# Adaptive-LayerNorm layer: the keys' projection ahead of the decays', three small loads on ScalarE's queue, fewer unread matmuls before the experts

## The chip, the cores and the metric

The kernel runs on the eight cores of one Trainium2 chip. Each core computes one of the eight sequences from start to end; nothing is exchanged between cores. The metric is device microseconds of the slowest core, and a time is the median of several runs. A core has five engines with instruction queues of their own: PE (TensorE, matrix products into PSUM), DVE (VectorE), ACT (ScalarE), POOL (GpSimd) and SP (SyncE, which only issues transfers here). They meet at semaphores only, and each works through its own list in the order in which it is written.

## The reference

For each sequence of 256 tokens with 256 features, a vector c gives six modulation vectors, `silu(c) @ wmod`: shift, scale and gate for an attention part and the same for an experts part. What is computed is

```
h = layernorm(x) * (1 + ca) + sa
x = x + ga * attention(h)         # gated delta rule: 16 key heads, 32 value heads, a scan over 256 tokens
h = layernorm(x) * (1 + cb) + sb
x = x + gb * experts(h)           # 16 experts, the best 2 of 4 groups, then the best 4 experts, plus a shared one
```

Inside attention, q, k, v and z are projections of h; q, k and v go through a causal convolution with 4 taps. Two further small projections of h give beta and the decay: `dt = softplus(h @ W_a + dt_bias)`, `decay = exp(-dt * exp(A_log))`. The scan over tokens is done in closed form by triangular inverses of 128x128 blocks.

## The kernel before, in words

The attention part handles the 16 heads as 8 units of two heads, n = 0 to 7, in a software pipeline over PE, ACT, DVE and POOL. The order on each engine is one list written out by hand at the end of that engine's block. A unit's weights come by a transfer issued by SP. Weights and activations of the large projections are split into a high and a low part (ACT rounds the high part, POOL or DVE subtracts to get the low part), and each projection is a sum of three products.

The head of the program, before the pipeline is filled, goes so:

- SP issues, in order, c (`cT`), the shift's columns of wmod (`wmod[:, 0]`), the identity, the scale's columns (`wmod[:, 1]`), the key columns of unit 0's weights (L311), `alog`, `dtb`, `wab`, and the rest of unit 0's weights (L306 to L315). ACT issues only x (L1111).
- DVE takes the moments of x and writes the normalised x, `xn` (L1748 and `standardise`, L102). ACT takes silu of c (L1114).
- PE runs ten `keep_busy` matmuls (L363). These multiply zeros, and nobody reads what they write; they stand in the list so that PE has matmuls to run while it waits. Then `modulate_first(0)` and `(1)` (L373): eight products with one column each that make the shift (0) and the scale (1). Then `turn_x` (L382) transposes `xn`, five more unread matmuls follow, `project_decays` (L390) makes the inputs of dt and beta from `hT`, and `project(0, "k", 0)` and `(0, "k", 1)` (L403, L404, L408) make unit 0's keys out of `hh` and `hl`, the two parts of `hT`. Thirteen unread matmuls stand before the queries' projection.
- ACT takes exp of `alog` (`rate`, L1117), rounds the keys' weights (`first_high_part("k")`, L1076) and writes `hh` (L1125) from the transposed `xn` with scale and shift. POOL then subtracts the low part of the keys' weights (L1376). DVE finishes the rate (L1655), keeps scale and shift (L1663, L1659) and writes `hT` and `hl` (`take_h`, L1673, L1677).
- ACT goes on with `take_softplus` (L1081 to L1086), which waits for `project_decays`, and after it, in its list, with `last_tap(0, "k")` (L979), which waits for the keys. The DVE convolution of the keys (L1513) and all of unit 0 wait for that tap.

The experts part is a second block; all engines meet before it. PE runs 14 unread matmuls (`keep_busy`, L2192), waits for the second layer norm's `xn`, transposes it (L2199), runs 7 unread matmuls, and starts the `up` products of 25 tiles of inner features (three shared, 22 routed), each 12 matmuls of 256 columns (L2155, L2156, L2161). After `up(0)` it makes the router's logits (L2207). While DVE ranks groups and experts (L2373 to L2406, up to `comb`), PE goes on with `up(1)` and so on. ACT takes silu of each tile (`gate`, L2249) and rounds the weights of a later tile; DVE multiplies (`half_gate`, L2338). There are four PSUM banks for `up`, so `up(s)` waits for `half_gate(s - 4)`. `half_gate(0)` to `(3)` stand among the ranking's steps in DVE's list, and `half_gate(4)` and later ones behind the last of them. After `up(BACK)` PE waits for `comb`, transposes it (L2222), and ACT and DVE cut it in three parts by turns (L2284, L2412, L2287, L2415, L2290, L2291), each of ACT's steps behind the silu and the rounding of tiles BACK, BACK + 1 and BACK + 2. `weigh` (L2169) spreads the parts after `up(11)`, and from there PE alternates `up`, `weigh` and `down`.

Of the kernel before, what the change touches and what calls it, by code (L numbers as in the profile page):

```python
# [112 lines left out]
def attention_phase(nc, k, ins):  # L113
# [6 lines left out]
    with ExitStack() as ctx:  # L120
# [63 lines left out]
        wmod = On[:].rearrange("p (w h a) n -> p w h (a n)", w=2, h=KH)  # L184
# [113 lines left out]
        @block.sync  # L298
        def _(sp):
            def load(n):  # L300
                sp.dma_start(of(W, n)[:], ins["wh"][n]).then_inc(of(w_loaded, n), 16)

            def load_wo(n):
                sp.dma_start(of(WO, n)[:].rearrange("p b v n -> p (b v n)"), ins["wo"][n]).then_inc(of(wo_loaded, n), 16)

            sp.dma_start(cT[:], ins["cT"]).then_inc(c_in, 16)  # L306
            for w in (0, 1):
                sp.dma_start(wmod[:, w], ins["wmod"][w]).then_inc(wmod_in[w], 16)
                if w == 0:
                    sp.dma_start(k.ident[:], ins["ident"]).then_inc(ident_in, 16)  # L310
            sp.dma_start(W[0][:, 0:FIRST_COLS], ins["wh"][0, :, 0:FIRST_COLS]).then_inc(keys_in, 16)  # L311
            sp.dma_start(k.alog[:], ins["alog"]).then_inc(alog_in, 16)
            sp.dma_start(k.dtb[:], ins["dtb"]).then_inc(ab_in, 16)
            sp.dma_start(k.wab[:], ins["wab"]).then_inc(ab_in, 16)
            sp.dma_start(W[0][:, FIRST_COLS:], ins["wh"][0, :, FIRST_COLS:]).then_inc(w_loaded[0], 16)  # L315
            sp.dma_start(k.dsel[:], ins["dsel"]).then_inc(dsel_in, 16)
            for dst, name in ((k.m1, "m1"), (k.mlev, "mlev"), (k.ident16, "ident16")):
                sp.dma_start(dst[:], ins[name]).then_inc(masks_in, 16)
            for b in LEVELS[:3]:
                sp.dma_start(N[b][:].rearrange("p q n -> p (q n)"), ins["ident8"]).then_inc(low_levels_in, 16)  # L320
            load(1)
            for b in LEVELS[3:]:
                sp.dma_start(N[b][:].rearrange("p q n -> p (q n)"), ins["ident8"]).then_inc(high_levels_in, 16)
            for n in (0, 1):
                load_wo(n)
            sp.dma_start(k.nw[:], ins["nw"]).then_inc(nw_in, 16)
            for dst, name in ((k.gate, "gate"), (k.low, "low"), (k.low4, "low4")):
                sp.dma_start(dst[:], ins[name]).then_inc(late_in, 16)
            for n in range(2, UNITS + 2):
                if n < UNITS:  # L330
                    for step in PROJECTIONS:
                        wait_emptied(sp, step, n - 2)
                    load(n)
                if n == UNITS + 1:
                    wait_emptied(sp, "KS", UNITS - 3)
                    wait_emptied(sp, "Ot0", UNITS - 3)
                    wait_emptied(sp, "Ot1", UNITS - 3)
                    sp.dma_start(k.wmod_rest, ins["wmod_rest"]).then_inc(k.wmod_rest_in, 16)
                if n >= UNITS:

                    for step in PROJECTIONS:
                        wait_emptied(sp, step, n - 2)
                    for r in range((n - UNITS) * F_PER_W, (n - UNITS + 1) * F_PER_W):
                        sp.dma_start(k.F[r], ins["fw"][r]).then_inc(k.f_early[n - UNITS], 16)
                if n == UNITS:
                    sp.dma_start(k.Ft[:], ins["fwt"]).then_inc(k.tail_loaded, 16)
                    sp.dma_start(k.F2t[:], ins["w2t"]).then_inc(k.tail_loaded, 16)
                    sp.dma_start(k.esel[:], ins["esel"]).then_inc(k.tail_loaded, 16)
                if n >= 4:
                    for c in range(CHUNKS):  # L350
                        sp.wait_ge(projected[c], n - 3)
                    load_wo(n - 2)
            for s in (0, 1):
                sp.wait_ge(w_loaded[s], 16 * (UNITS // 2))
                sp.wait_ge(wo_loaded[s], 16 * (UNITS // 2))
            sp.wait_ge(late_in, 48)

        @block.tensor
        def _(pe):
            def keep_busy(times, step="res1_0", n=0):  # L360
                wait_free(pe, step, n)
                for _ in range(times):
                    pe.matmul(bank(step), zeros[:], zeros[:].unsqueeze(1).broadcast_to([P, 4, P]),  # L363
                              start=True, stop=True)

            def modulate_first(w):

                if w == 0:
                    pe.wait_ge(c_silu, 1)
                pe.wait_ge(wmod_in[w], 16)  # L370
                for f in range(KH):
                    for h in range(KH):
                        last = pe.matmul(ps_mod[w][:, f:f + 1], wmod[:, w, h, f * P:(f + 1) * P], k.scT[:, h:h + 1],  # L373
                                         start=(h == 0), stop=(h == KH - 1))
                last.then_inc(mod_ready, 1)

            def turn_x():
                pe.wait_ge(ident_in, 16)
                pe.wait_ge(xn_done, 1)
                for f in range(KH):  # L380
                    for j in range(CHUNKS):
                        last = pe.transpose(x_turned[f][:, j * P:(j + 1) * P], ln1.xn[:, j, f * P:(f + 1) * P],  # L382
                                            k.ident[:])
                    last.then_inc(x_in_banks, 1)

            def project_decays():
                pe.wait_ge(ab_in, 32)
                pe.wait_ge(h_done, KH)
                for h in range(KH):
                    last = pe.matmul(ab, k.wab[:, h, :], k.hT[:, h, :], start=(h == 0), stop=(h == KH - 1))  # L390
                last.then_inc(ab_projected, 1)

            def project(n, step, b):

                s, which = SPLIT[step]
                out = bank(step)[:, b * T:(b + 1) * T]
                if b == 0:
                    pe.wait_ge(low_done[s], 2 * n + which + 1)
                    wait_free(pe, step, n)
                if (n, step, b) == (0, "k", 0):  # L400
                    pe.wait_ge(hh_done, KH)
                for h in range(KH):
                    pe.matmul(out, Wh[s][:, b, h, :], k.hh[:, h, :], start=(h == 0), stop=False)  # L403
                    pe.matmul(out, Wl[s][:, b, h, :], k.hh[:, h, :], start=False, stop=False)  # L404
                if (n, step, b) == (0, "k", 0):
                    pe.wait_ge(hl_done, 1)
                for h in range(KH):
                    last = pe.matmul(out, Wh[s][:, b, h, :], k.hl[:, h, :], start=False, stop=(h == KH - 1))  # L408
                if b == PER_UNIT - 1:
                    fills(last, step)  # L410
# [171 lines left out]
            pe.wait_ge(zeroed, 1)  # L582
            keep_busy(10)
            modulate_first(0)
            modulate_first(1)
            turn_x()
            keep_busy(5, "k", 0)
            project_decays()
            project(0, "k", 0)
            project(0, "k", 1)  # L590
            keep_busy(13, "q", 0)
            project(0, "q", 0)
            project(0, "q", 1)
# [366 lines left out]
        def _(act):  # L960
# [148 lines left out]
                act.preload_act_table_set(SILU_SET)  # L1109

            act.dma_start(k.x[:], ins["x"]).then_inc(x_in, 16)  # L1111
            act.preload_act_table_set(SILU_SET)
            act.wait_ge(c_in, 16)
            act.activation(k.scT[:], cT[:], ACT.Silu).then_inc(c_silu, 1)  # L1114
            act.preload_act_table_set(EXP_LN_SET)
            act.wait_ge(alog_in, 16)
            act.activation(rate[:], k.alog[:], ACT.Exp).then_inc(rate_read, 1)  # L1117
            first_high_part("k")
            act.wait_ge(shift_kept, 1)
            act.wait_ge(scale_kept, 1)  # L1120
            for f in range(KH):
# [381 lines left out]
        def _(dve):  # L1503
# [243 lines left out]
            for j in range(CHUNKS):  # L1747
                dve.bn_stats(ln1.stats[:, j, :], k.x[:, j, :]).then_inc(stats_done, 1)  # L1748
            ln1.standardise(dve, k, stats_done, moments_done, var_done, rstd_done, xn_done)
            keep_rate()  # L1750
            keep_scale()
            keep_shift()
            take_h()
            time_steps()
            convolve(0, "k", 1)
            accumulate_decays()
# [271 lines left out]
def experts_phase(nc, k, ins, out):  # L2028
# [7 lines left out]

    ALU, ACT, AX, fp32, fp32r, bf16 = k.ALU, k.ACT, k.AX, k.fp32, k.fp32r, k.bf16
    per = EXPERTS // GROUPS
    UP_BANKS, HALVES, SPLITS, SCALED, AHEAD, BACK = 4, 12, 4, 4, 11, 7
    with ExitStack() as ctx:  # L2040
        def sb(nm, shape, dt=fp32):
            return ctx.enter_context(nc.sbuf_tensor(nm, shape, dt))
# [95 lines left out]
        def _(pe):  # L2138
# [53 lines left out]
                    pe.matmul(ps[:, 3, :], k.ident16[:], k.N[LEVELS[-1]][:, 0:4, :].rearrange("p q n -> p (q n)"),  # L2192
                              start=True, stop=True)

            keep_busy(14)
            pe.wait_ge(xn_done, 1)
            for f in range(KH):
                for j in range(CHUNKS):
# [9 lines left out]
                                         k.gate[:, h, :], start=(h == 0), stop=(h == KH - 1))  # L2208
                last.then_inc(logits_done, 1)

            keep_busy(7)
            pe.wait_ge(hh_done, KH)
            for s in range(AHEAD):
                up(s)
# [363 lines left out]
```

## Time and profile before

| | |
|---|---|
| median of the runs | 373.57 us |
| lowest run | 373.21 us |
| the profiled execution | 373.77 us |
| its span on the slowest core, core 3 | 371.9 us |
| spans of the eight cores | 369.5 to 371.9 us |
| busy PE / DVE / ACT / POOL on core 3 | 95% / 80% / 70% / 56% |

The profiled execution takes 1.9 us more than its longest span, the time around the program's first and last instruction. Its page is of core 3. Times in the views are microseconds from the start of that core's span. A row of the order-of-time view has the start, the duration, the engine, the line, the operation, the tile written and the tiles read, the shape, how many instructions are merged, and in brackets the idle time before and what ended it. Ends of matmuls are modelled, so differences between starts are the better measure on PE. The granted clock is a share of TensorE's 2.4 GHz: 1.00 is that level, 0.50 is 1.2 GHz. A core's record of the clock can lack its first change, and then reads 1.00 up to the next.

### The profile page before, as it was taken

How to read it: one execution, taken by the hardware profiler on the slowest of the kernel's cores; microseconds unless marked ns; L12 is line 12 of the kernel's file. 1: busy time of each engine (PE TensorE's matmuls, PEld its weight loads, DVE VectorE, ACT ScalarE, POOL GpSimd, SP SyncE). 2: the span in 40 equal slices, each digit the busy share in tenths (PEclk: the TensorE clock that was granted, in tenths of full speed). 3: DMA queues.
4: the chain of work that ended last, by engine and by line, in shares of the span. 5: the costliest groups of instructions: out<-in, count | busy, mean ns of one | idle time of the engine just before them, and what ended most of it. 6: DMA issues, size and time to landing. Idle time of an engine off the chain costs nothing. (4 is left out here: it accounts for less than half of the span.)

```text
span 371.9 us, 9278 instructions; the slowest of 8 cores (369.5 to 371.9 us)
## 1 busy us (share of the span) xinstructions
PE 355.1 (95%) x3424; PEld 312.4 (84%) x3424; DVE 298.1 (80%) x625; ACT 259.6 (70%) x702; POOL 208.4 (56%) x186
## 2 busy tenths in 40 slices
PE   6988899998999999999999999999999999999995
PEld 3555768888989999999999999999878758899994
DVE  3398989989997997998799799787746367969975
ACT  2572777797788978887887797869764426397563
POOL 0148566547637855683674594376031226499974
PEclk9699999999999999999999999999999999999998
DMA  7980040220040060032015005400641029900000
GB/s 171 314 275 1 4 170 2 81 94 4 3 171 2 2 229 4 2 110 119 2 50 182 2 2 132 157 2 3 193 150 56 2 41 290 334 18 0 2 3 28
DMA packets 9548, 31.63 MB, mean 85 GB/s; under 512 B 2016, under 2 KB 2752, under 8 KB 8352
## 3 DMA queue, kind: packets, MB, share of 16 engines
q1 hardware_dynamic: 9216, 30.52, 26.0%
q8 instruction: 28, 0.46, 0.5%
q10 hardware_dynamic: 288, 0.52, 0.4%
q14 instruction: 16, 0.13, 0.1%
HBM read 30.78 MB, written 0.26 MB: 83 GB/s over the span
## 5 line engine op out<-in xcount | busy, mean ns | idle before, releaser
L1376 POOL TENSOR_TENSOR Wl<-W,Wh 128x512 fp32r<-128x512 f32 x48 | 61.6, 1292 | 69.7 <-ACT Wh L973 53.6
L1028 ACT ACTIVATE XZ<-ps 128x512 f16<-128x512 f32 x80 | 46.3, 605 | 15.6 <-PE ps L480 15.4
L403 PE MATMUL ps<-hh,Wh 128*128 128x256 f32 x192 | 54.7, 307 | 1.7 <-DVE PT L1563 0.6
L1384 POOL TENSOR_TENSOR U<-Araw,ident 128x512 f16<-128x512 f32 (+1 forms) x32 | 41.5, 1305 | 22.9 <-DVE Araw L1555 22.8
L404 PE MATMUL ps<-hh,Wl 128*128 128x256 f32 x192 | 49.9, 282 | 0.0
L1582 DVE TENSOR_TENSOR N<-ps,mlev 128x256 f16<-128x256 f32 x96 | 37.8, 415 | 7.4 <-PE ps L467 7.2
L1513 DVE SCALAR_TENSOR_TENSOR rawv<-ps,W,rawv 128x255 f32<-128x255 f32 (+2 forms) x96 | 41.6, 474 | 0.8
L403 PEld LDWEIGHTS ps<-hh,Wh 128*128 128x128 f32 x192 | 36.3, 189 | 5.1 <-issue 3.5
L408 PE MATMUL ps<-hl,Wh 128*128 128x256 f32 x192 | 38.5, 282 | 0.0
L1036 ACT ACTIVATE Y<-ps 128x512 f32<-128x512 f32 x48 | 28.8, 600 | 11.7 <-PE ps L498 9.9
L404 PEld LDWEIGHTS ps<-hh,Wl 128*128 128x128 f32 x192 | 36.6, 190 | 0.0
L1398 POOL TENSOR_TENSOR oscale<-omean,half 128x4 f32<-128x4 f32 x16 | 16.4, 1024 | 32.7 <-ACT omean L1068 32.7
L453 PE MATMUL ps<-Y,U 128*128 128x128 f32 x256 | 34.2, 276 | 0.2 <-issue 0.2
L546 PE MATMUL ps<-WO,gated 128*128 128x256 f32 x128 | 33.3, 384 | 0.0
L453 PEld LDWEIGHTS ps<-Y,U 128*128 128x128 f32 x256 | 32.0, 191 | 1.2 <-issue 0.6
L408 PEld LDWEIGHTS ps<-hl,Wh 128*128 128x128 f32 x192 | 29.7, 190 | 0.0
L973 ACT ACTIVATE Wh<-W 128x512 fp32r<-128x512 f32 x45 | 28.2, 635 | 0.0
L467 PEld LDWEIGHTS ps<-XZ,U 128*128 128x128 f16 x384 | 19.7, 97 | 7.5 <-issue 4.0
L2155 PE MATMUL ps_ffn<-hh,Fh 128*128 128x256 f32 x96 | 26.0, 292 | 0.0
L480 PE MATMUL ps<-XZ,N 128*128 128x64 f16 x384 | 25.6, 193 | 0.0
L2156 PE MATMUL ps_ffn<-hh,Fl 128*128 128x256 f32 x96 | 25.0, 281 | 0.0
L546 PEld LDWEIGHTS ps<-WO,gated 128*128 128x128 f32 x128 | 22.6, 190 | 2.3
(221 smaller groups left out, 1020.6 us busy)
## 6 DMA issues: line engine op xcount, KB each, us to landing
W<-in_wh SPq DMA_DIRECT2D x7, 1552.0 KB, 8.0
F_rest<-in_fw SPq DMA_DIRECT2D x16, 384.0 KB, 11.0
WO<-in_wo SPq DMA_DIRECT2D x8, 512.0 KB, 4.1
W<-in_fw SPq DMA_DIRECT2D x8, 384.0 KB, 6.1
N<-in_ident SPq DMA_DIRECT2D x6, 256.0 KB, 9.6
W<-in_wh SPq DMA_DIRECT2D x1, 1280.0 KB, 9.5
late<-in_wmod_rest SPq DMA_DIRECT2D x1, 1024.0 KB, 6.8
On<-in_wmod SPq DMA_DIRECT2D x2, 256.0 KB, 5.5
```

The costliest lines, as they stand in the source:

```text
L403: pe.matmul(out, Wh[s][:, b, h, :], k.hh[:, h, :], start=(h == 0), stop=False)
L404: pe.matmul(out, Wl[s][:, b, h, :], k.hh[:, h, :], start=False, stop=False)
L408: last = pe.matmul(out, Wh[s][:, b, h, :], k.hl[:, h, :], start=False, stop=(h == KH - 1))
L453: last = pe.matmul(bank(step)[:, q * P:(q + 1) * P], left(q), right(q), start=True, stop=True)
L546: last = pe.matmul(yacc[:, c, :] if n < UNITS - 1 else y_last[c], gated[:, c, q * P:(q + 1) * P], of(WO, n)[:, b, v, :], start=(n == UNITS ...
L973: act.activation(Wh[s][:], projection_weights(n, step), ACT.Copy).then_inc(high_done[s], 1)
L1028: ins = act.activation(both, bank(step).rearrange("p (w j b) -> p w j b", w=2, b=b), ACT.Copy)
L1036: empties(act.activation(Y[:, 4 * c:4 * c + 4, :].rearrange("p q n -> p (q n)"), bank(step), ACT.Copy), step)
L1376: pool.tensor_tensor(Wl[s][:], projection_weights(n, step), Wh[s][:].bitcast(fp32), ALU.subtract) \
L1384: pool.tensor_tensor(out[:, 4 * c:4 * c + 4, :], Araw[:, c].rearrange("p b v t -> p (b v) t"), k.ident[:].unsqueeze(1).broadcast_to([P, 4, ...
L1513: last = dve.scalar_tensor_tensor(out[:, b, back:T], src[:, b, 0:T - back], tap(n, step, back, b), out[:, b, back:T], ALU.mult, ALU.add)
L1582: empties(dve.tensor_tensor(half(N[b][:], b, g, 0), columns(bank(step)[:, 0:256], b), mask, ALU.mult), step)
```

## The change

At the head, the scale's columns of wmod, `alog` and `dtb` leave SP's list and are issued by ACT: the first right behind x, the two others behind ACT's first table load. On PE, `turn_x` moves ahead of `modulate_first(1)`, with one unread matmul on either side; three unread matmuls instead of five stand before the keys' projection; and `project_decays` moves behind it. On ACT the keys' weights are rounded ahead of the exp of `alog`. On DVE the shift is kept before the scale, and the rate is finished behind `take_h`. In the experts part the two groups of unread matmuls go from 14 to 9 and from 7 to 5, and BACK goes from 7 to 8.

```diff
@@ attention, sync @@
             sp.dma_start(cT[:], ins["cT"]).then_inc(c_in, 16)
-            for w in (0, 1):
-                sp.dma_start(wmod[:, w], ins["wmod"][w]).then_inc(wmod_in[w], 16)
-                if w == 0:
-                    sp.dma_start(k.ident[:], ins["ident"]).then_inc(ident_in, 16)
+            sp.dma_start(wmod[:, 0], ins["wmod"][0]).then_inc(wmod_in[0], 16)
+            sp.dma_start(k.ident[:], ins["ident"]).then_inc(ident_in, 16)
             sp.dma_start(W[0][:, 0:FIRST_COLS], ins["wh"][0, :, 0:FIRST_COLS]).then_inc(keys_in, 16)
-            sp.dma_start(k.alog[:], ins["alog"]).then_inc(alog_in, 16)
-            sp.dma_start(k.dtb[:], ins["dtb"]).then_inc(ab_in, 16)
             sp.dma_start(k.wab[:], ins["wab"]).then_inc(ab_in, 16)
@@ attention, tensor @@
             keep_busy(10)
             modulate_first(0)
+            keep_busy(1, "k", 0)
+            turn_x()
+            keep_busy(1, "k", 0)
             modulate_first(1)
-            turn_x()
-            keep_busy(5, "k", 0)
-            project_decays()
+            keep_busy(3, "k", 0)
             project(0, "k", 0)
             project(0, "k", 1)
+            project_decays()
             keep_busy(13, "q", 0)
@@ attention, scalar @@
             act.dma_start(k.x[:], ins["x"]).then_inc(x_in, 16)
+            act.dma_start(wmod[:, 1], ins["wmod"][1]).then_inc(wmod_in[1], 16)
             act.preload_act_table_set(SILU_SET)
+            act.dma_start(k.alog[:], ins["alog"]).then_inc(alog_in, 16)
+            act.dma_start(k.dtb[:], ins["dtb"]).then_inc(ab_in, 16)
             act.wait_ge(c_in, 16)
             act.activation(k.scT[:], cT[:], ACT.Silu).then_inc(c_silu, 1)
             act.preload_act_table_set(EXP_LN_SET)
+            first_high_part("k")
             act.wait_ge(alog_in, 16)
             act.activation(rate[:], k.alog[:], ACT.Exp).then_inc(rate_read, 1)
-            first_high_part("k")
@@ attention, vector @@
+            keep_shift()
+            keep_scale()
+            take_h()
             keep_rate()
-            keep_scale()
-            keep_shift()
-            take_h()
@@ experts @@
-    UP_BANKS, HALVES, SPLITS, SCALED, AHEAD, BACK = 4, 12, 4, 4, 11, 7
+    UP_BANKS, HALVES, SPLITS, SCALED, AHEAD, BACK = 4, 12, 4, 4, 11, 8
@@ experts, tensor @@
-            keep_busy(14)
+            keep_busy(9)
             pe.wait_ge(xn_done, 1)
...
-            keep_busy(7)
+            keep_busy(5)
             pe.wait_ge(hh_done, KH)
```

## Rows read from the trace of the kernel before

**Rows 1.** The cores' view: span and mean granted clock of three cores.

```profile
core 1: 369.5 us, clock 0.993
...
core 3: 371.9 us, clock 0.988
...
core 6: 370.9 us, clock 0.997
```

**Rows 2.** Order of time, ACT, the keys' last tap: cores 1, 3 and 6.

```profile
14.79 0.84 ACT L979 ACTIVATE rawk<-ps,W 128x256 f32<-128x256 f32 x2
...
17.12 0.84 ACT L979 ACTIVATE rawk<-ps,W 128x256 f32<-128x256 f32 x2
...
15.92 0.84 ACT L979 ACTIVATE rawk<-ps,W 128x256 f32<-128x256 f32 x2
```

**Rows 3.** Order of time, PE of core 3, the head.

```profile
6.01 1.02 PE L373 MATMUL ps<-scT,On 128*128 128x1 f32 x8 [0.81 <-DMA On<-in_wmod]
8.53 1.87 PE L373 MATMUL ps<-scT,On 128*128 128x1 f32 x8 [1.50 <-DMA On<-in_wmod]
10.26 1.09 PE L382 MATMUL ps<-ident,DQS 128*128 128x128 f32 x4
...
13.42 1.88 PE L390 MATMUL ps<-hT,wab 128*64 128x256 f32 x4
15.23 0.38 PE L403 MATMUL ps<-hh,Wh 128*128 128x256 f32 x1
...
16.76 2.98 PE L363 MATMUL ps<-zeros 128*128 128x512 f16 x13
```

**Rows 4.** Core 3 by windows: PE busy, granted clock, DMA share, GB/s.

```profile
8.20:8.40 0.20, 0.00 (x0) 0.62 0.97 223
...
15.00:15.20 0.20, 0.20 (x1) 0.81 1.15 400
```

**Rows 5.** Order of time, PE of core 6, the same stretch.

```profile
5.23 1.71 PE L373 MATMUL ps<-scT,On 128*128 128x1 f32 x8
7.34 1.87 PE L373 MATMUL ps<-scT,On 128*128 128x1 f32 x8 [0.40 <-DMA On<-in_wmod]
9.07 1.09 PE L382 MATMUL ps<-ident,DQS 128*128 128x128 f32 x4
9.96 2.34 PE L363 MATMUL ps<-zeros 128*128 128x512 f16 x5
12.23 1.87 PE L390 MATMUL ps<-hT,wab 128*64 128x256 f32 x4
14.02 0.39 PE L403 MATMUL ps<-hh,Wh 128*128 128x256 f32 x1
```

**Rows 6.** Order of time: ACT of core 1, then POOL and SP of core 3.

```profile
9.36 1.18 ACT L1125 ACTIVATE hh<-ps,modT 128x256 fp32r<-128x256 f32 x2
...
10.33 1.26 POOL L1376 TENSOR_TENSOR Wl<-W,Wh 128x512 fp32r<-128x512 f32 x1 [3.99 <-ACT Wh L1076]
...
2.58 0.43 SPq L311 DMA_DIRECT2D W<-in_wh  x1
```

**Rows 7.** Core 3 by windows, all engines: busy time of each, granted clock, DMA share, GB/s.

```profile
4.00:4.50 0.50, 0.50 (x3) 0.22 (x2) 0.12 (x1) 0.40 (x2) 0.00 (x0) 1.00 0.11 4
```

**Rows 8.** Order of time, core 3, the experts: PE, DVE and ACT.

```profile
303.06 3.18 PE L2192 MATMUL ps_ffn<-N,ident 128*128 128x512 f16 x14 [0.65 <-PEq L120]
...
304.32 0.73 DVE L102 TENSOR_SCALAR ln_xn<-x,ln_moments,ln_rstd 128x256 f32<-128x256 f32 x2 [0.81 <-POOL ln_rstd L91]
...
324.63 0.39 PE L2222 MATMUL ps_ffn<-ident,comb 128*16 128x128 f32 x2 [0.60 <-DVE comb L2406]
...
324.50 0.74 DVE L2338 TENSOR_TENSOR half<-silu,ps_ffn 128x256 f32<-128x256 f32 x2
...
329.57 0.41 ACT L2291 ACTIVATE csplit<-comb_rows 16x256 bf16<-16x256 f32 x1
...
330.89 0.28 PE L2169 MATMUL ps_ffn<-csplit,esel 96*128 96x256 bf16 x1
```

## The prediction, made before the result was known

> **What bounds the kernel now.** I began with the cores' view, because the time is that of the slowest of eight cores which all do the same work. Core 3 needs 371.9 us, core 6 370.9 and core 1 369.5 [rows 1]. Next I looked for the point at which they part: the last tap of the keys on ACT, behind which all of unit 0 queues, starts at 17.12, 15.92 and 14.79 us [rows 2]. Span less tap is 354.8, 355.0 and 354.7. So from that tap on every core takes the same time within 0.3 us, and what a core loses or gains ahead of it arrives whole at the end. The profiled execution took 373.77 us, 1.9 more than core 3's span and 0.2 more than the median of 373.57; my sum is against 373.77.
>
> Then PE's order of time in the head. On core 3 PE waits for the scale's columns until 8.53, transposes from 10.26, then runs five unread matmuls, the decays from 13.42 and the keys from 15.23 to 16.76 [rows 3]. ACT's softplus must follow the decays, and the tap follows the softplus: tap less end of decays is 17.12 - 15.23 = 1.89 us. So **the end of the decays is the gate**, not the keys.
>
> The clock decides the prices there. On core 3 it fell from 2.4 to 1.2 GHz between 8.2 and 8.4 us, after PE had run little but one-column matmuls and waits since 6.0, and came back between 15.0 and 15.2, after transposes, unread matmuls and decays had run without a gap from 10.26 [rows 4, 3]. Core 6 has no such record, but its five unread matmuls take (12.23 - 9.96) / 5 = 0.45 us each [rows 5], against 2.98 / 13 = 0.23 on core 3 after 16.76 [rows 3]: it ran at 1.2 GHz too, and already its first one-column matmuls took 1.71 us against 1.02 on core 3, so it was low from the start. I call such a core **cold**. On the three cores the decays ran low and the keys high, because five unread matmuls and the decays stood ahead of the keys.
>
> **The change part by part.**
>
> *Transfers.* SP loses three issues of 0.43 us [rows 6], one of them ahead of the keys' weights, which so come 0.4 us earlier, and all later loads 1.3 us earlier; no engine waits for those. The scale's columns are issued right behind x. In core 3 the DMA engines carry 4 GB/s from 4.0 to 4.5 [rows 7], so there is room for them, and I expect them at 6.5 to 7.6 instead of 8.53. PE gets to them at about 8 to 9, so they are off the path. ACT pays three issues; silu of c may slip by half a microsecond, and the ten unread matmuls cover it. By the Trainium skill's page DMA: Bandwidth & Descriptors, section Issuing engines are not separate DMA queues, transfers issued by different engines share the same 16 DMA engines and interleave, and only the time on the issuing sequencer is saved. By that rule shift and scale would slow each other down and the shift would land later; the idle half microsecond shows that the engines are not always full, so the trace agrees in part.
>
> From the rows alone: the shift came at 6.01 on core 3 and at or before 5.23 on core 6 [rows 3, 5], so on a cold core it may come 0 to 0.8 later, hardly earlier. I take 0, because 5.23 is that core's own row; the other end is rival 4.
>
> *Rate behind the keys' weights, shift before scale.* Short instructions, off the path: `hh` waits for the scale. Before, the keys' low part was ready at 10.33 + 1.26 = 11.59 [rows 6], held up by `alog` and the rate; 0.4 for the issue and some 0.3 for the rate make it about 10.9. This binds only if the clock stays up.
>
> *PE's new order, on a cold core*, with core 6's prices as differences of starts [rows 5]: eight one-column matmuls 9.07 - 7.34 = 1.73, transposes 0.89, an unread matmul 0.45, decays 1.79. From 5.23: shift 1.73, unread 0.45, transposes 0.89, unread 0.45, scale 1.73, which ends at 10.5. DVE keeps the scale, which no row here shows; one of the two 128x256 steps in 0.73 [rows 8] bounds it at 0.37, and I take 0.3 with the semaphores. ACT writes `hh` in 1.18 [rows 6]: the keys start at 11.95. The three unread matmuls (1.35) lie beside that. The keys take 16.76 - 15.23 = 1.53 at 2.4 GHz [rows 3]. At 1.2 GHz no row shows them; the bounds are 1.53 (no effect) and 3.06 (twice, as the unread matmuls: 0.45 to 0.23), and I take 3.0, since the unread matmuls are the nearest and they double. Decays: 1.79 low, half of that high. Low throughout: 11.95 + 3.0 + 1.79 = 16.74, tap at 16.74 + 1.89 = **18.6**. Against core 3's 17.12 this is +1.5 us. If the clock is back when the keys start: 11.95 + 1.53 + 0.9 + 1.89 = 16.3, or -0.8. With the shift 0.8 late and all low: 19.4, or +2.3.
>
> *A core like core 3*, whose clock is up at first and falls at 8.3: shift 6.01 to 7.03, transposes, scale until about 9.2 to 9.5, keys from 10.7 to 11.0, tap at 17.4 to 17.7 when keys and decays run low. It no longer sets the time; the cold core does.
>
> *Why low.* Before, the gapless run of wide matmuls ahead of the keys was 14.02 - 9.07 = 5.0 us on core 6 [rows 5]. Now it is 1.35 us of unread matmuls behind a run of one-column ones, and then the keys. The work that brought the clock back stands behind the keys now, or is gone.
>
> *Experts.* Nine unread matmuls take 9/14 of 3.18 = 2.04 us and end at 305.1; `xn` is written at 304.32 + 0.73 = 305.05 [rows 8], so the transposes start 1.0 to 1.1 us earlier, and `hh`, `hl`, logits and ranking follow. The two dropped from the second group were beside `hh`. Take -1.0.
>
> BACK = 8 costs. PE waited 0.60 us for `comb` before its transposes at 324.63 [rows 8]. Now it is to do `up(8)` first, but `up(8)` needs `half_gate(4)`, which stands behind `comb` in DVE's list and ends near 324.9 [rows 8]. So nothing fills that wait; `up(8)` starts 0.3 us later than the transposes did, and these come one `up` later, 12 matmuls of the keys' kind and so about 1.5 us. The split of `comb`, ready at 329.57 + 0.41 = 329.98, would be ready up to 1.8 later, at 331.8, where PE before came to it at 330.89 [rows 8]. PE is full from there to the end. The cost is +0.3 (PE's own wait) to +0.9 (the split late by all of it); I take +0.6. Experts: -1.0 + 0.6 = -0.4, bounds -0.8 and 0.
>
> **Sum.** 373.77 + 1.5 - 0.4 = 374.9 us; own range 373.9 to 376.2.
>
> **The rivals.**
>
> 1. *The clock is back by the keys.* On a cold core the scale's matmuls, the three unread ones and the first keys do what transposes, unread matmuls and decays did. For it: on core 3 the clock came back in the middle of such work. Against: that work had lasted from 10.26 to 15.1 there, and the keys now come after less of it. The slowest tap would be 16.3 on a cold core: 373.77 - 0.8 - 0.4 = 372.6 us, range 372.1 to 373.9 when it comes back between the keys' first and last matmul.
> 2. *The other side, clearly faster: the clock never falls, and no core is cold.* The unread matmul on either side of the transposes and the earlier scale keep it up. Then on core 3 the scale ends at about 9, the keys' low part at 10.9 becomes the wait, the keys end at 12.4, the decays at 13.3 and the tap comes at 15.2: -1.9 and -0.4, 371.5 us. It decides at one place: the granted clock at the first matmul of the keys on the slowest core. Against: core 6 was low before any line that changes, in the ten unread matmuls that stay.
> 3. *Slower by more.* The second, shorter cover at the experts lets the clock fall there. A low stretch like core 3's, 15.1 - 8.3 = 6.8 us [rows 4], at half speed where PE is full costs 3.4 us: 378.3 us. Against: the gaps that open are some 0.3 us, less than the 0.60 at `comb`, which left no mark.
> 4. *The shift lands late.* Scale and shift share the DMA engines, and the shift comes at 6.01 as on core 3 while the core is cold: tap at 19.4, 373.77 + 2.3 - 0.4 = 375.7 us. For it: the shift is ready hardly before 5.23 on core 6, and 256 KB more are in flight. Against: the half microsecond of idle DMA engines [rows 7]. The Trainium skill's page on DMA named above speaks for it.
> 5. *The change doesn't do what it says*: taps as before, and the experts' gain eaten by BACK: 373.8 us.
>
> **How the numbers follow.** Forecast 0.50, rival 1 0.20, rival 2 0.15, rival 3 0.03, rival 4 0.08, rival 5 0.04. The likeliest gives 374.9. The range is 371.9 to 376.2: it holds the forecast's own, rivals 1, 4 and 5 and the slower edge of rival 2. Two per cent is 7.5 us, about what a measurement of this kernel can tell from no change; every case lies inside it, and only something unseen doesn't: faster 0.02, same 0.95, slower 0.03. The sign is another matter: slower than before by some amount 0.61, faster 0.35.
>
> **What would show it.** In the cores' view after, span less tap should again be one number, 0.4 us below before. PE's order of time should show 12 matmuls of the keys at about 0.24 us apart on the slowest core, decays at 0.45, and the tap at 18 to 19; matmuls 0.12 apart there would make rival 1 or 2 right. At the experts the transposes should start 1.0 us sooner after the meeting point than before, PE should wait for a `half` and not for `comb` before `up(8)`, and `weigh` should come 0.3 to 0.9 us later when counted from the logits. I'd be wrong if the slowest core's tap came before 17.

## The result, and the profile after

The changed kernel takes 376.48 us where the kernel before takes 373.44: a ratio of 1.0079, 95% interval 1.0067 to 1.0091. It is slower by 3.0 us; the prediction said 1.1 us, and 376.48 lies 0.28 above its range. The profiled execution took 376.2 us. Executions in which one die fell to a lower granted clock and took some per cent longer (395.19 us in one of four of the kernel before) are left out of every ratio.

The cores' view of the changed kernel, the core with the shortest span and the slowest:

```profile
core 0: 372.5 us, clock 0.989
...
core 7: 374.4 us, clock 1.000
```

Order of time on ACT of core 7, the slowest core, from `hh` to the keys' last tap (start, duration, engine, line, operation, tiles, shape; in brackets the idle time ahead and who ended it):

```profile
13.02 1.26 ACT L1126 ACTIVATE hh<-ps,modT 128x256 fp32r<-128x256 f32 x2 [2.19 <-issue]
18.12 0.47 ACT L1079 ACTIVATE gated<-ps,dtb 32x256 f32<-32x256 f32 x1 [3.84 <-PE ps L386]
...
19.90 0.84 ACT L977 ACTIVATE rawk<-ps,W 128x256 f32<-128x256 f32 x2
```

The slowest tap has gone from 17.12 [rows 2] to 19.90, by 2.8 us. Span less tap is 374.4 - 19.90 = 354.5 here and 354.5 or 354.6 on all eight cores, where it was 354.7 to 355.0. So the whole loss lies ahead of the tap, and what comes behind it gained 0.3. The experts have next to no part in that gain: from their first unread matmul to the end of the span the eight cores take 68.8 to 68.9 us here and 68.8 to 69.1 before. The gain lies between the tap and the experts, 285.6 to 285.7 us instead of 285.8 to 286.1.

Order of time on PE of the same core, which answers to [rows 3, 5]:

```profile
0.99 4.45 PE L359 MATMUL ps<-zeros 128*128 128x512 f16 x10 [0.99 <-DVE zeros L1739]
7.67 1.84 PE L369 MATMUL ps<-scT,On 128*128 128x1 f32 x8 [2.23 <-DMA On<-in_wmod]
9.37 0.59 PE L359 MATMUL ps<-zeros 128*128 128x512 f16 x1
9.75 1.06 PE L378 MATMUL ps<-ident,DQS 128*128 128x128 f32 x4
10.60 0.63 PE L359 MATMUL ps<-zeros 128*128 128x512 f16 x1
11.03 1.71 PE L369 MATMUL ps<-scT,On 128*128 128x1 f32 x8
12.60 1.44 PE L359 MATMUL ps<-zeros 128*128 128x512 f16 x3
14.42 0.55 PE L399 MATMUL ps<-hh,Wh 128*128 128x256 f32 x1 [0.39 <-ACT hh L1126]
...
17.00 1.08 PE L386 MATMUL ps<-hT,wab 128*64 128x256 f32 x4
18.01 2.33 PE L359 MATMUL ps<-zeros 128*128 128x512 f16 x10
```

Three things are to be seen. The shift's columns come at 7.67, after PE has idled for 2.23 us; they came at 5.23 or earlier and at 6.01 [rows 5, 3]. The keys run from 14.42 to 17.00, 2.58 us against 1.53 [rows 3]; on all eight cores they take 2.6 to 2.9. And the decays stand behind them and take 1.01 us, so they ran at 2.4 GHz: the clock was back by then. The tap still comes 1.89 us behind the decays.

Core 7 shows no fall of the granted clock, though its unread matmuls are 0.45 us apart: it was low from its first matmul. On core 0 the fall is on record. Its windows (PE busy, the other engines, granted clock, DMA share, GB/s):

```profile
9.20:9.40 0.20, 0.20 (x4) 0.20 (x4) 0.00 (x0) 0.20 (x1) 0.00 (x0) 0.59 0.89 256
...
15.80:16.00 0.20, 0.20 (x1) 0.00 (x0) 0.00 (x0) 0.00 (x0) 0.00 (x0) 0.50 1.92 496
16.00:16.20 0.20, 0.20 (x2) 0.08 (x2) 0.00 (x0) 0.00 (x0) 0.00 (x0) 0.84 1.04 351
```

0.50 is 1.2 GHz. On core 0 keys (11.39 to 14.22) and decays (14.22 to 16.12) lie in that stretch.

The experts, order of time on PE of core 7, against [rows 8]:

```profile
305.54 2.10 PE L2193 MATMUL ps_ffn<-N,ident 128*128 128x512 f16 x9 [0.65 <-PEq L120]
307.58 0.66 PE L2200 MATMUL ps_ffn<-ident,ln_xn 128*128 128x128 f32 x4
...
326.60 0.36 PE L2156 MATMUL ps_ffn<-hh,Fh 128*128 128x256 f32 x1 [1.01 <-DVE half L2339]
...
328.12 0.38 PE L2223 MATMUL ps_ffn<-ident,comb 128*16 128x128 f32 x2
...
333.24 0.28 PE L2170 MATMUL ps_ffn<-csplit,esel 96*128 96x256 bf16 x1 [0.44 <-ACT csplit L2292]
```

The transposes start 2.04 us after the first unread matmul. Ahead of `up(8)` PE waits 1.01 us for `half`, where it waited 0.60 for `comb`, and 0.44 more for `csplit` ahead of `weigh`, where it had not waited. `weigh` comes 333.24 - 305.54 = 27.70 us after the first unread matmul; before it was 330.89 - 303.06 = 27.83. So of the 1.0 us that the transposes gained 0.1 is left at `weigh`. The transposes of the kernel before, on core 3:

```profile
306.08 0.60 PE L2199 MATMUL ps_ffn<-ident,ln_xn 128*128 128x128 f32 x4
```

From the transposes to `weigh` is 330.89 - 306.08 = 24.81 us there and 333.24 - 307.58 = 25.66 in the changed kernel.

### The profile page after: what moved, and what is told of

The parts are those of the page before. It is cut to its first block and busy times, and to the rows that moved or that the text cites. A ratio compares the mean times of both kernels' runs of the same rounds, so it can differ in the third digit from the quotient of the medians.

```text
span 374.4 us, 9264 instructions; the slowest of 8 cores (372.5 to 374.4 us)
## 1 busy us (share of the span) xinstructions
PE 354.8 (95%) x3417; PEld 313.2 (84%) x3417; DVE 294.8 (79%) x625; ACT 259.5 (69%) x702; POOL 208.1 (56%) x186
## 5 line engine op out<-in xcount | busy, mean ns | idle before, releaser
L1399 POOL TENSOR_TENSOR oscale<-omean,half 128x4 f32<-128x4 f32 x16 | 16.4, 1023 | 32.7 <-ACT omean L1066 32.7
L463 PE MATMUL ps<-XZ,U 128*128 128x64 f16 x384 | 24.0, 192 | 0.6 <-ACT XZ L1026 0.3
```

Of the source, the lines that this page charges most:

```text
L463: last = pe.matmul(columns(bank(step)[:, 0:256], b)[:, q], of(U16, n)[:, 4 * g + q, :], half(of(XZ, n)[:, 0], b, g, 0)[:, q], start=True, ...
```

## The experiments

Three questions: does the loss come from the place of the keys, from the late shift, or from the clock that the unread matmuls leave behind; what is each part of the experts' change worth; and do the pieces add up? All ratios are to the kernel before on the same chip; 0.001 is 0.37 us. "Tap" is the latest of the eight cores', in the profiled execution.

| kernel | median us | ratio, 95% interval | tap |
|---|---|---|---|
| as changed | 376.48 | 1.0079 [1.0067, 1.0091] | 19.90 |
| scale by SP | 375.30 | 1.0065 [1.0053, 1.0078] | 18.73 |
| old order on PE | 372.78 | 0.9996 [0.9988, 1.0005] | 16.10 |
| decays first | 374.14 | 1.0030 [1.0018, 1.0042] | 17.92 |
| long fill | 373.64 | 1.0017 [1.0005, 1.0028] | 17.50 |
| before, 9 and 5 unread | 373.03 | 0.9972 [0.9961, 0.9983] | 16.33 |
| before, experts' part whole | 373.37 | 0.9983 [0.9973, 0.9993] | 16.29 |
| head's part alone | 377.11 | 1.0081 [1.0062, 1.0099] | 19.90 |
| as changed, BACK = 7 | 376.20 | 1.0057 [1.0040, 1.0073] | 19.47 |
| before, long fill | 372.01 | 0.9968 [0.9956, 0.9979] | 14.85 |
| combined, new queues | 371.20 | 0.9940 [0.9920, 0.9960] | 14.64 |
| combined, scale by SP | 371.85 | 0.9962 [0.9948, 0.9977] | 16.32 |
| combined, old order | 371.97 | 0.9963 [0.9949, 0.9977] | 16.57 |

**Scale by SP.** To the changed kernel:

```diff
             sp.dma_start(k.ident[:], ins["ident"]).then_inc(ident_in, 16)
+            sp.dma_start(wmod[:, 1], ins["wmod"][1]).then_inc(wmod_in[1], 16)
...
-            act.dma_start(wmod[:, 1], ins["wmod"][1]).then_inc(wmod_in[1], 16)
```

> The changed kernel with the scale's columns on SP's queue again, behind the identity, as in the kernel before; PE's new order and everything else of the change stay. Theory: of the 2.8 us that the slowest core's tap came later (17.12 to 19.90), about half is the shift's columns landing late (7.67 instead of 5.23 to 6.01), because the scale's 256 KB travel beside them from ACT's queue. Then the shift lands at 5.2 to 6.1 again, the slowest tap comes at 17.8 to 18.6 and the time is 374.2 to 375.0 us, some 1.5 to 2.3 less than the 376.5 of the changed kernel. Rival: the shift is late for another reason (x ahead on ACT's queue, the decays' small vectors, chance); it still lands at 6.3 to 7.7, the tap stays near 19.9 and the time near 376.5.

The shift's matmuls start at 4.75 to 6.22 on the eight cores, where they started at 6.29 to 7.67. So the scale's 256 KB on the other queue had made them late; the rival falls. Over all runs with ten unread matmuls the median start is 5.35 us with the scale on SP's queue (32 cores of four kernels) and 6.39 with it on ACT's (40 cores of five). On the chip of this run alone the medians are 5.70 here and 6.21 and 6.33 in the next two kernels, which keep it on ACT's queue, so the 7.67 of the changed kernel is the late end of a scatter. But the time came down by 0.5 us only, by the ratios (their intervals overlap), and by 1.0 between the profiled executions. PE and ACT of core 6, one of the two slowest:

```profile
5.43 1.84 PE L370 MATMUL ps<-scT,On 128*128 128x1 f32 x8
...
12.18 0.55 PE L400 MATMUL ps<-hh,Wh 128*128 128x256 f32 x1 [0.39 <-ACT hh L1126]
...
15.01 1.90 PE L387 MATMUL ps<-hT,wab 128*64 128x256 f32 x4
16.84 2.98 PE L360 MATMUL ps<-zeros 128*128 128x512 f16 x13
...
18.73 0.84 ACT L978 ACTIVATE rawk<-ps,W 128x256 f32<-128x256 f32 x2
```

The shift came 2.24 us earlier than on core 7 of the changed kernel, the tap 1.17. The rest went into the clock: the keys took 2.83 instead of 2.58 and the decays 1.83 instead of 1.01, because they now lie earlier and the clock was not yet back. My theory's half was too much.

**Old order on PE.** The queues stay as changed:

```diff
             modulate_first(0)
-            keep_busy(1, "k", 0)
-            turn_x()
-            keep_busy(1, "k", 0)
             modulate_first(1)
-            keep_busy(3, "k", 0)
+            turn_x()
+            keep_busy(5, "k", 0)
+            project_decays()
             project(0, "k", 0)
             project(0, "k", 1)
-            project_decays()
```

> The changed kernel with PE's order of before in the head (shift, scale, transposes, five unread matmuls, decays, keys); all transfers and DVE's and ACT's new order stay. Theory: the other half is the keys ahead of the decays at 1.2 GHz. With the shift still late (6.3 to 7.7) a cold core does shift until 9.4, scale until 11.1, transposes until 12.0, unread matmuls until 14.25, decays until 15.4 to 16.0; tap at 17.3 to 17.9, time 373.7 to 374.4 us. Rival: the lateness of the shift carries nearly all of it and the order is free: tap 19 to 20, time 375.7 to 376.5.

The ratio goes from 1.0079 to 0.9996: PE's order is worth 3.1 us, all of the loss and more than I expected. The shift starts at 5.55 to 6.57, later on the whole than with the scale on SP's queue, and yet the slowest tap is 16.10. What the shift loses, the scale gives back: PE goes from the one to the other without a wait on seven cores and waits until 7.56 on core 2, where it once waited until 8.53 [rows 3]. In this order the move between the queues costs nothing that shows.

**Decays first.** One line moved in the changed kernel:

```diff
             keep_busy(3, "k", 0)
+            project_decays()
             project(0, "k", 0)
             project(0, "k", 1)
-            project_decays()
```

> The changed kernel with one line moved: the decays' projection again ahead of the keys' (behind the three unread matmuls); transposes stay between shift and scale, transfers stay. Theory: the decays can start when h is written, near 14.2 on the slowest core, and take 1.0 to 1.8; the keys' 2.6 us leave the path to the tap. Decays end at 15.4 to 16.0, tap at 17.3 to 17.9, time 373.7 to 374.4 us. Rival: the keys cost nothing there, because the decays would run at the low clock and wait for h as long: tap 19 or later, time 375.7 to 376.5.

It gives back 1.8 of the 3.0 us, as the theory said. Core 1 of this run, its second slowest, PE and ACT:

```profile
12.49 1.94 PE L386 MATMUL ps<-hT,wab 128*64 128x256 f32 x4 [0.28 <-DVE hT L1674]
14.36 0.58 PE L399 MATMUL ps<-hh,Wh 128*128 128x256 f32 x1
...
17.08 2.98 PE L359 MATMUL ps<-zeros 128*128 128x512 f16 x13
...
15.85 0.37 ACT L1084 ACTIVATE O<-ps 32x256 f32<-32x256 f32 x1
17.28 0.84 ACT L977 ACTIVATE rawk<-ps,W 128x256 f32<-128x256 f32 x2 [1.05 <-PE ps L404]
```

The last softplus step is done at 16.2 and ACT waits 1.05 us for the keys, which are low here too and end at 17.08. So with the decays first the softplus lies beside the keys and the gate is the later of the two; with the keys first, keys, decays and softplus follow one another. That is the price of the order: 1.89 us of softplus come out from under the keys.

**Long fill.** `keep_busy(10)` at the start of the changed kernel's PE list becomes `keep_busy(15)`.

> The changed kernel with 15 instead of 10 unread matmuls at the very start, so that on a core that begins at 1.2 GHz PE has no idle 2.2 us before the shift. Theory A: the core stays low because PE idles there; without the gap the clock is up by the shift or soon after, transposes and scale take half, the keys start near 12 on such a core and the slowest tap becomes that of the cores that begin at 2.4 GHz, 18.0 to 18.6: 374.6 to 375.1 us. Theory B: one-column matmuls and the wait for hh keep the clock low whatever stands ahead of them; tap near 19.9, time 376.3 to 376.7.

Theory A, and by more than it said: 2.3 us less. The fill on core 2, the longest of the eight, and on core 3, the shortest, with the shift behind each:

```profile
0.99 6.32 PE L359 MATMUL ps<-zeros 128*128 128x512 f16 x15 [0.99 <-DVE zeros L1739]
7.14 0.95 PE L369 MATMUL ps<-scT,On 128*128 128x1 f32 x8
...
0.99 4.73 PE L359 MATMUL ps<-zeros 128*128 128x512 f16 x15 [0.99 <-DVE zeros L1739]
6.67 1.02 PE L369 MATMUL ps<-scT,On 128*128 128x1 f32 x8 [0.95 <-DMA On<-in_wmod]
```

Fifteen unread matmuls would take about 15 x 0.45 = 6.7 us at 1.2 GHz and 15 x 0.23 = 3.5 at 2.4; all eight fills lie between, 4.73 to 6.32. So every core begins at 1.2 GHz and comes up while these run, at a moment that differs from core to core. Ten of them took 4.45 us, all at 1.2 GHz, on core 7 of the changed kernel, and its shift then took 1.84. After fifteen the eight one-column matmuls of the shift took 0.95 to 1.02 on every core. What I had called a cold core is no kind of core: it is one on which the unread matmuls ended too soon in that execution. On seven cores the tap came at 15.6 to 16.4. Core 7 had its tap at 17.50: its clock fell again at 12.2 to 12.4, among the keys, after one-column matmuls and 1.02 us of waiting for `hh`.

**The experts' part.** Four kernels: in the kernel before 9 and 5 unread matmuls instead of 14 and 7, with BACK = 7, and with BACK = 8; in the changed kernel 14 and 7 with BACK = 7 (the head's part alone), and BACK = 7 alone.

> The kernel before with one part of the change, fewer unread matmuls at the experts (9 and 5 instead of 14 and 7); the place of the combination's transposes stays (BACK = 7), the head is untouched. Theory: the transposes of xn start 1.0 us sooner after the meeting point and all behind them follows: -1.0 us, 372.4 us where the kernel before takes 373.4. Rival: the shorter cover lets the clock fall at the experts, +2 to +3 us; second rival: the gain is swallowed by the wait for comb, which DVE's ranking sets: 0.

> The kernel before with the experts' part of the change whole: 9 and 5 unread matmuls and the combination's transposes behind up(8) instead of up(7). Theory: the 1.0 us of the shorter cover less 0.85 us for the later transposes (in the changed kernel PE idled 1.01 us for half before up(8) and 0.44 us for csplit before weigh): -0.1 to -0.4, 373.0 to 373.3 us. Rival: no price for the place, as -1.0: 372.4.

> The changed kernel with the experts' part undone (14 and 7 unread matmuls, BACK = 7): the head's part alone. Theory: the whole loss is in the head, so this is slower than the changed kernel by the experts' 0.1 to 0.4: 376.6 to 376.9 us, +3.2 to +3.5 on the kernel before. Rival: part of the loss comes from the experts or from an interaction of both; then this is at or below 376.

> The changed kernel with the combination's transposes behind up(7) again, the shorter cover kept. Theory: 0.7 to 0.85 us less than the changed kernel: 375.6 to 375.8 us, +2.2 to +2.4 on the kernel before. Rival: the place costs nothing, 376.5.

The shorter cover gives 1.0 us (0.9972), as said. With BACK = 8 it is 0.6 (0.9983), a little more than I expected, and the intervals of the two overlap. The head's part alone is 1.0081, so it is slower by all that the changed kernel loses; its distance from the changed kernel is too small to tell. BACK = 7 in the changed kernel gives 0.8 back, with overlapping intervals. The profiles of these four hold a stretch of granted clock 0.81 in the experts (last section), so the place of the transposes is read from the runs without it. From the transposes of `xn` to `weigh` the changed kernel and the four kernels above take 25.65 to 25.70 us on all 40 cores with BACK = 8; the three combinations below take 24.84 to 24.90 on their 24 cores with BACK = 7. Core 1 of "combined, new queues":

```profile
302.27 0.65 PE L2200 MATMUL ps_ffn<-ident,ln_xn 128*128 128x128 f32 x4
...
327.13 0.28 PE L2170 MATMUL ps_ffn<-csplit,esel 96*128 96x256 bf16 x1
```

The difference, 0.8 us, is what BACK = 8 costs. The chip isn't its cause: "before, long fill" and the combinations ran on one chip, and it takes 24.79 to 24.81 there, as the kernel before does. From the experts' first unread matmul to the end of the span the combinations take 68.0 to 68.2 us and "before, long fill" 68.9, both with BACK = 7: the shorter cover is worth 0.9. With BACK = 8 the changed kernel takes 68.8 to 68.9. So at a granted clock of 1.00 the two parts of the experts' change cancel. In the stretch of 0.81 BACK = 8 costs less: from the first unread matmul to the end the medians of the two kernels with the old head are 69.2 and 68.7 us, 0.5 apart, which fits the 0.4 between their ratios.

**Combinations.** All three have 15 unread matmuls at the start, the decays ahead of the keys and BACK = 7; they keep 9 and 5 unread matmuls at the experts. "New queues" is the changed kernel with these three edits; "scale by SP" has the scale's columns on SP's queue as well; "old order" has PE's order of before. The fourth run is the kernel before with nothing but the longer fill.

> The kernel before with one number changed: 15 instead of 10 unread matmuls at the very start. Theory, from the run with the long fill: every core begins at 1.2 GHz and comes up during the unread matmuls, between 3.5 and 6.8 us; ten of them end at 5.2 at the latest, before some cores are up, and such a core stays low through the one-column matmuls. With fifteen every core is up when the shift starts (at most 1.2 us later than before); shift and scale end by 9.3, transposes and five unread matmuls by 11, decays by 12: slowest tap 14 to 15 instead of 17.1, 370.8 to 372.0 us where the kernel before takes 373.4. Rival: the clock falls again during the one-column matmuls and the wait for the scale, as it did on core 3 between 8.2 and 8.4; then the slowest tap stays at 16.5 to 17.5 and the time at 373 to 374 us.

> The changed kernel with three lines altered: decays' projection ahead of the keys' again, 15 unread matmuls at the start, combination's transposes behind up(7). Theory: the three gains add up. With the clock up a core whose clock was up had its tap at 13.24 with the decays first (core 3 of that run), with the shift at 6.1; with the shift at 6.5 to 7.2 the taps come at 13.6 to 14.5, and span less tap is 354.5: 369.8 to 370.7 us, 2.7 to 3.6 less than the kernel before. Rival: PE's idle time for h, which is longer with the clock up, lets it fall ahead of the keys on some core; the tap there comes after decays that end by 12.5 still, but q and what follows start later, and span less tap grows by a microsecond: 371 to 372 us.

> The kernel of the run before this one, with the scale's columns on SP's queue behind the identity. Theory: the shift lands 1.1 us earlier (4.7 to 6.2), but the fifteen unread matmuls now end later than that on some cores, 5.6 to 7.3, so that the slowest core gains 0 to 0.5: 369.5 to 370.5 us. Rival: the scale's later landing takes the shift's place, and it is 0 to 0.5 slower.

> The changed kernel with PE's order of before in the head (shift, scale, transposes, five unread matmuls, decays, keys), 15 unread matmuls at the start and BACK = 7. Theory: when the clock is up, the place of the transposes matters little: shift at 7.2 at the latest, scale to 9.0, transposes 9.5, unread matmuls 10.7, decays 11.7: taps 13.3 to 14.3, 369.7 to 370.6 us, within 0.3 us of the run with the decays moved alone. Rival: the sixteen one-column matmuls in a row let the clock fall on some core, as core 3 of before did; tap 16, 372 us.

One number changed in the kernel before, ten to fifteen, makes it 1.2 us faster (0.9968), a little less than the 1.4 to 2.6 that I expected; the latest tap came 2.3 us earlier, but span less tap grew to between 354.7 and 356.0. The growth lies between the tap and the experts (285.8 to 287.2 us, before 285.8 to 286.1); its cause stays open. "New queues" is the fastest by its median, 0.9940, that is 2.2 us under the kernel before (1.5 to 3.0) and 5.2 under the changed one. The cores' view, and PE and ACT of core 1, the one with the latest tap:

```profile
core 0: 367.6 us, clock 1.000
...
core 5: 368.4 us, clock 0.997
```

```profile
6.85 1.02 PE L369 MATMUL ps<-scT,On 128*128 128x1 f32 x8
...
8.75 0.95 PE L369 MATMUL ps<-scT,On 128*128 128x1 f32 x8
...
11.77 1.05 PE L386 MATMUL ps<-hT,wab 128*64 128x256 f32 x4 [1.40 <-DVE hT L1674]
12.75 0.38 PE L399 MATMUL ps<-hh,Wh 128*128 128x256 f32 x1
...
14.28 2.98 PE L359 MATMUL ps<-zeros 128*128 128x512 f16 x13
...
14.64 0.84 ACT L977 ACTIVATE rawk<-ps,W 128x256 f32<-128x256 f32 x2
```

Shift, scale, decays and keys all run at 2.4 GHz here; seven taps lie in the 13.6 to 14.5 us that I expected, this one 0.14 behind. The eight spans lie within 0.8 us of each other, where they lay 2.4 apart [rows 1]. But this is the fastest of five executions, which took 370.16 to 372.60 us, and the median of 371.20 lies in the rival's 371 to 372 and not in the theory's 369.8 to 370.7. In the execution of 372.60 the span of core 2 was 370.8 us, at a mean granted clock of 0.990. The other two combinations are 0.8 us slower, with intervals that overlap this one's, so their rank isn't shown. Their profiles show the fall of the clock that was the rival for "new queues" and for "old order". PE of core 6 of "scale by SP", and its windows:

```profile
9.04 0.81 PE L360 MATMUL ps<-zeros 128*128 128x512 f16 x3
...
12.04 1.89 PE L387 MATMUL ps<-hT,wab 128*64 128x256 f32 x4 [2.20 <-DVE hT L1674]
13.86 0.58 PE L400 MATMUL ps<-hh,Wh 128*128 128x256 f32 x1
...
16.12 2.98 PE L360 MATMUL ps<-zeros 128*128 128x512 f16 x13
```

```profile
12.00:12.50 0.50, 0.46 (x2) 0.29 (x3) 0.50 (x1) 0.00 (x0) 0.19 (x1) 0.60 0.59 183
12.50:13.00 0.50, 0.50 (x3) 0.30 (x2) 0.29 (x2) 0.00 (x0) 0.00 (x0) 0.50 0.74 258
```

PE waited 2.20 us for `hT`, the clock fell as the decays began, and decays and keys took 1.82 and 2.26 us. In "old order" it fell during the sixteen one-column matmuls on cores 2 and 3 (2.42 and 2.18 us where the others took 1.84 to 1.92).

## Why the prediction was right and wrong, step by step

**Span less tap is one constant, and the decays' end is the gate.** Right: 354.5 or 354.6 on eight cores, tap 1.89 us behind the decays' end on core 7. The gate moves to the keys when the decays go first.

**The shift's landing: the step that failed.** "I take 0, because 5.23 is that core's own row." 5.23 is the moment when that core's ten unread matmuls were through; it bounds the landing from above, and says nothing of how much later it may come when more is in flight. It came at 7.67, so 2.44 us later than the value I took and 1.66 later than in rival 4, which named the right cause and took 6.01 as its end. The half microsecond of idle DMA engines [rows 7] was read as room, but it lies ahead of the transfers, not among them. Core 7 of the changed kernel has it too, and behind it the engines are busy:

```profile
4.00:4.50 0.50, 0.50 (x3) 0.22 (x2) 0.50 (x2) 0.50 (x1) 0.00 (x0) 1.00 0.00 0
4.50:5.00 0.50, 0.50 (x3) 0.03 (x1) 0.47 (x4) 0.50 (x1) 0.00 (x0) 1.00 0.02 8
5.00:5.50 0.50, 0.44 (x2) 0.00 (x0) 0.11 (x1) 0.04 (x1) 0.31 (x1) 1.00 1.32 315
```

On that core the shift's 256 KB took 6.4 us from issue to landing and the scale's 6.6; on the eight cores the shift's took 5.0 to 6.4. With the scale on SP's queue the two took 3.1 to 5.8 on the eight cores. The trace of before has the landing itself: on core 6 the shift's transfer was issued at 1.18 and took 3.5 us, so it was there at about 4.7, half a microsecond ahead of the 5.23 at which PE came to it. What the step cost is less than its 2.44 us: with the shift at 5.43 the tap came 1.17 us earlier, because the clock took the rest. The Trainium skill's page DMA: Bandwidth & Descriptors, section Issuing engines are not separate DMA queues, states that transfers issued by different engines interleave on the same 16 DMA engines. These runs agree: with the scale on ACT's queue the median start of the shift was 6.39 us, with it on SP's 5.35. The prediction gave that sentence too little weight.

**PE's order up to the keys.** Right in its sum, with luck in its parts. From the start of the shift to the keys I had 11.95 - 5.23 = 6.72 us; core 7 took 14.42 - 7.67 = 6.75, all at 1.2 GHz. Shift to the end of the scale took 12.60 - 7.67 = 4.93 where I had 5.25, and from there to the keys 1.82 where I had 1.48; the two misses cancel.

**Keys 3.0, decays 1.79, low throughout.** Half right. The keys were low on all eight cores, as forecast, and rival 1 (clock back by the keys) and rival 2 (never falls) fall. Low throughout, as on cores 0, 1, 3 and 6, the keys took 2.83. But on the slowest core the clock came back near the end of the keys: 2.58 and 1.01, so 1.2 us less than I had. With the shift at 5.43, in "scale by SP", keys 2.83 and decays 1.83 gave a tap 13.30 us behind the shift; my chain has 13.4. So the chain was sound for the landing that I assumed.

The tap then: 18.6, and 2.44 for the shift, less 0.42 for the keys and 0.78 for the decays, gives 19.84; measured 19.90.

**Cores like core 3 no longer set the time.** Right: cores 0, 2, 4 and 5 had the shift at 2.4 GHz and taps at 18.0 to 18.6 (I had 17.4 to 17.7, with the shift at 6.01 where it came at 6.3 to 7.3); the latest four were those with a slow shift.

**Experts, -1.0 + 0.6 = -0.4.** BACK was mis-sized, and that span less tap fell by 0.3 is luck. The experts' stretch is as long as before: the cover gave 0.9 there, and BACK cost 0.8 to 0.9, the upper end of +0.3 to +0.9, where I took 0.6. PE's wait grew by 0.41 ahead of `up(8)` and 0.44 appeared ahead of `weigh`: the split of `comb` came late by nearly all of the `up`, which I had taken only in part. The 0.2 to 0.3 us gained lie between the tap and the experts, which the sum put at nothing; the kernels with the changed lists on SP, ACT and DVE have them (medians of 285.6 to 285.7 us against 285.9 in the kernel before and in the two with only the experts' part), and no run separates which line gives them. Rival 3 didn't occur: the granted clock was 1.00 in the experts.

**The sum and the range.** The sum's base, one execution of 373.77, is 0.3 above the median of 373.44, and the profiled execution of the changed kernel is 0.3 below its own. Between the two profiled executions the change costs 2.4 us where the sum has 1.1; the late shift, less what the clock gave back, makes 1.2 of the difference. The range ended at 376.2, half a microsecond over rival 4. It was built from a late end of the shift read off another core of the same kernel, which no row of before bounded from above; that is how the time fell out of it.

## What to carry to other kernels

A start time with no wait ahead of it says only that the input had landed by then; before a second load is put on another queue beside one that PE waits for, ask what each does when both share the DMA engines. When a projection is moved ahead of another, look at what was hidden beside the first one: here 1.89 us of softplus had lain beside the keys. When a forecast for a long stretch agrees, take the stretch apart before calling it right: here the 0.3 us came from another place than the one forecast. And unread matmuls at the start do their work only if they last until the clock is up on every core: five more were worth 2.3 us in the changed kernel and 1.2 in the kernel before.

## What the runs showed of the hardware

The moment at which TensorE first reached 2.4 GHz differed from core to core and from execution to execution, within the 4.7 to 6.4 us that fifteen unread matmuls took on the 40 cores of five kernels; the granted clock printed 1.00 during the low start, so that only the spacing of the matmuls (0.45 us against 0.23) shows it.

In the profiles of the four experts' runs the granted clock was 0.81 for some 15 to 25 us of the experts' stretch, on all eight cores. Core 5 of "head's part alone":

```profile
312.00:315.00 3.00, 3.00 (x18) 2.34 (x17) 2.62 (x9) 2.88 (x6) 2.29 (x2) 1.00 0.93 291
...
327.00:330.00 3.00, 3.00 (x25) 3.00 (x24) 2.00 (x4) 2.10 (x5) 2.18 (x2) 0.81 0.00 0
```

PE is busy without a gap there, so this is not idling; span less tap was 355.3 to 356.1 in that run. That kernel has the old cover of 14 and 7, so the shorter cover isn't the reason. The three combinations and "before, long fill" ran on the same chip afterwards and had 1.00 in the whole stretch, with PE 97% busy from 310 to 330 us on core 5 of "new queues". The cause stays open.
